# Turning the next pair's rows with VectorE's 32x32 block transpose in place of TensorE's

### What does this kernel compute?

```python
z_l = jnp.einsum('bnd,ed->bne', h, W_lang)
z_g = jnp.einsum('bnd,ed->bne', h, W_grav)
v = jnp.einsum('bnd,ed->bne', h, W_V)
zn = z_l / jnp.maximum(jnp.linalg.norm(z_l, axis=-1, keepdims=True), EPS)
A_l = jnp.maximum(jnp.einsum('bnd,bmd->bnm', zn, zn), 0.0) * not_eye
A_g = jnp.exp(-d2 / (2.0 * sigma * sigma)) * not_eye      # d2: squared distances of the rows of z_g
K = w_l * row_stochastic(A_l, adj) + (1.0 - w_l) * row_stochastic(A_g, adj)
out = jnp.einsum('bnm,bmd->bnd', K, v) @ W_O.T
x = layernorm(h + out)
```

### What was edited?

The pair's rows are no longer loaded as rows. Four DMAs, one for each quarter of the partitions, load them in runs of 32 floats (128 bytes), so that `x_tr` holds blocks of 32 by 32 at the places where their transposes belong. VectorE transposes each block in place, four instructions of 128x512 for a pair; ScalarE takes the high half from `x_tr` in SBUF, and VectorE the low half. The items `t0` to `t3` leave TensorE's list and the ring of banks. The next load waits for the last low half (`xT_ready`); `l0` waits for the same semaphore. On VectorE the block transposes of the next pair stand ahead of the first diagonals of the gram matrices.

```diff
+BLOCK = 32
+def pair_blocks(out, pair, b, quarter):
+    return out.rearrange("(g s) (i b) (t q a) -> g q b t (s i) a", s=b, b=BLOCK, q=P // BLOCK, a=BLOCK)[pair, quarter]
...
-        self.x_tr = sb("x_tr", [P, self.BATCHES * C // P, D])
+        self.x_tr = sb("x_tr", [P, D // P, self.BATCHES * C])
...
+    def load_blocks(self, sp, pair):
+        for quarter in range(P // BLOCK):
+            rows = slice(BLOCK * quarter, BLOCK * (quarter + 1))
+            sp.dma_start(self.x_tr[rows].rearrange("p t (i a) -> p t i a", a=BLOCK),
+                         pair_blocks(self.out, pair, self.BATCHES, quarter)).then_inc(self.xtr_loaded, 16)
...
-            sp.dma_start(self.x_tr[:], pair_chunks(self.out, 0, self.BATCHES)).then_inc(self.xtr_loaded, 16)
+            self.load_blocks(sp, 0)
...
-FULL = ("t0", "t1", "t2", "r0", "t3", "v0", "r1", "v1", "h0", "v2", "v3", "h1",
+FULL = ("r0", "v0", "r1", "v1", "h0", "v2", "v3", "h1",
...
-                    sp.wait_ge(ring_free, order.filled("t3"))
-                    sp.dma_start(x_tr[:], pair_rows(following)).then_inc(xtr_loaded, 16)
+                    sp.wait_ge(xT_ready, ND * u + 2 * ND)
+                    operands.load_blocks(sp, following)
...
+            def x_high(u, par, t):                       # ScalarE
+                act.wait_ge(xT_raw, ND * u + ND + t + 1)
+                nc.scalar.activation(xT2[1 - par][:, HI, t], x_tr[:, t], ACT.Copy).then_inc(xT_hi, 1)
...
+                x_highs(0)
                 halves_out(0, 0)
-                highs("t0")
+                x_highs(1)
                 halves_out(0, 1)
-                highs("t1", "t2")
+                x_highs(2)
                 halves_out(1, 0)
                 exps(0)
-                highs("t3")
+                x_highs(3)
...
+            def x_transposed(u, par, t):                 # VectorE
+                dve.wait_ge(xtr_loaded, BLOCK_LOADS * u + 2 * BLOCK_LOADS)
+                nc.vector.transpose(x_tr[:, t], x_tr[:, t]).then_inc(xT_raw, 1)
+            def x_low(u, par, t):
+                dve.wait_ge(xT_hi, ND * u + ND + t + 1)
+                nc.vector.tensor_tensor(xT2[1 - par][:, LO, t], x_tr[:, t], xT2[1 - par][:, HI, t].bitcast(F32),
+                                        ALU.subtract).then_inc(xT_ready, 1)
...
+                x_transposes(0, 1)
                 diagonals(0, 0)
-                lows("t0")
+                x_transposes(2, 3)
+                x_lows(0)
                 diagonals(0, 1)
                 squares(0)
-                lows("t1", "t2")
+                x_lows(1, 2)
                 diagonals(1, 0)
                 cosines(0)
-                lows("t3")
+                x_lows(3)
...
-            def transpose_x(order, name):                # TensorE
-                bank, t = claim(order, name), int(name[1])
-                for i in range(BC):
-                    ins = nc.tensor.transpose(ring[:, bank, i * P:(i + 1) * P], x_tr[:, i, t * P:(t + 1) * P], ident[:])
-                ins.then_inc(ring_full, 1)
...
                 half_gram(0, 0)
-                x_chunks(0)
                 half_gram(0, 1)
-                x_chunks(1, 2)
                 half_gram(1, 0)
                 column_norms(0)
                 add_transposed(0)
-                x_chunks(3)
                 half_gram(1, 1)
```

More of the change, by code:

```diff
@@ L726 @@
 BANKS = 4
-OPENING = ("a0", "a1", "a2", "a3", "t0", "t1", "t2", "t3", "b0", "b1", "b2", "b3",
+OPENING = ("a0", "a1", "a2", "a3", "b0", "b1", "b2", "b3",
            "l0", "l2", "l1", "l3", "g0", "g2", "g1", "g3")
 ATTEND = ("r0", "v0", "r1", "v1", "h0", "v2", "v3", "h1")
-FULL = ("t0", "t1", "t2", "r0", "t3", "v0", "r1", "v1", "h0", "v2", "v3", "h1",
+FULL = ("r0", "v0", "r1", "v1", "h0", "v2", "v3", "h1",
         "k0", "l0", "k1", "l2", "k2", "l1", "k3", "l3", "g0", "g2", "g1", "g3")
-TURNOVER = ("t0", "t1", "t2", "r0", "t3", "v0", "r1", "v1", "h0", "v2", "v3", "h1",
+TURNOVER = ("r0", "v0", "r1", "v1", "h0", "v2", "v3", "h1",
             "a0", "a1", "a2", "a3", "b0", "b1", "b2", "b3",
@@ L840, in kernel_similarity_layers @@
         first_vo = sem("first_vo")
+        xT_raw = sem("xT_raw")
+        xT_hi = sem("xT_hi")
+        xT_ready = sem("xT_ready")
         gram_full = sem("gram_full")
@@ L866, in kernel_similarity_layers @@
         START = 1
+        BLOCK_LOADS = 16 * (P // BLOCK)
         LAST = PAIRS - 1
@@ L886, in target @@
             i = int(name[1])
-            if name[0] == "t":
-                return xT2[1 - par][:, HI, i], xT2[1 - par][:, LO, i]
             if name[0] in "lg":
@@ L900, in _ @@
         def _(sp):
-            sp.wait_ge(ring_free, FIRST.filled("t3"))
-            sp.dma_start(x_tr[:], pair_rows(1)).then_inc(xtr_loaded, 16)
+            sp.wait_ge(xT_ready, ND)
+            operands.load_blocks(sp, 1)
             sp.wait_ge(ring_free, FIRST.filled("b3"))
@@ L929, in _ @@
             sp.wait_ge(y_stored, START + 16 * B * LAYERS * PAIRS)
-            sp.wait_ge(xtr_loaded, 16 * LAYERS * PAIRS)
+            sp.wait_ge(xtr_loaded, BLOCK_LOADS * LAYERS * PAIRS)
         @block.gpsimd
@@ L969, in layer_scalars @@
                 nc.scalar.activation(inv_s2[:], small[:, 1:2], ACT.Exp, scale=-2.0).then_inc(scalar_exp, 1)
+            def x_high(u, par, t):
+                act.wait_ge(xT_raw, ND * u + ND + t + 1)
+                nc.scalar.activation(xT2[1 - par][:, HI, t], x_tr[:, t], ACT.Copy).then_inc(xT_hi, 1)
             layer_scalars(0)
+            for t in range(ND):
+                x_high(-1, 1, t)
             act.wait_ge(wvo_full, 1)
@@ L1009, in normalise, with x_highs @@
                                              scale=rstd[:, i:i + 1]).then_inc(y_ready, 1)
+                def x_highs(*chunks):
+                    if "l0" in names:
+                        for t in chunks:
+                            x_high(u, par, t)
+                x_highs(0)
                 halves_out(0, 0)
-                highs("t0")
+                x_highs(1)
                 halves_out(0, 1)
-                highs("t1", "t2")
+                x_highs(2)
                 halves_out(1, 0)
                 exps(0)
-                highs("t3")
+                x_highs(3)
                 halves_out(1, 1)
@@ L1080, in layer_scalars @@
                 nc.vector.tensor_copy(small[:, 5:6], inv_s2[:]).then_inc(coef_ready, 1)
+            def x_transposed(u, par, t):
[5 more added lines that the diff above has]
+                                        ALU.subtract).then_inc(xT_ready, 1)
             dve.wait_ge(consts_loaded, 48)
             layer_scalars(0)
+            for t in range(ND):
+                x_transposed(-1, 1, t)
             for c in range(NC):
@@ L1091, in _ @@
                                     ALU.subtract).then_inc(first_vo, 1)
+            for t in range(ND):
+                x_low(-1, 1, t)
             for name in OPENING:
@@ L1196, in row_moments, with x_transposes, x_lows @@
                     nc.vector.tensor_scalar(nmean[:, of], mv[:, of, 0], -1.0, None, ALU.mult).then_inc(ve_ready, 1)
+                def x_transposes(*chunks):
+                    if "l0" in names:
+                        for t in chunks:
+                            x_transposed(u, par, t)
+                def x_lows(*chunks):
+                    if "l0" in names:
+                        for t in chunks:
+                            x_low(u, par, t)
+                x_transposes(0, 1)
                 diagonals(0, 0)
-                lows("t0")
+                x_transposes(2, 3)
+                x_lows(0)
                 diagonals(0, 1)
                 squares(0)
-                lows("t1", "t2")
+                x_lows(1, 2)
                 diagonals(1, 0)
                 cosines(0)
-                lows("t3")
+                x_lows(3)
                 gaussians(0)
@@ L1269, in half_products @@
                         ins.then_inc(ring_full, 1)
[L1270 to L1273, removed]
             def projection(order, name, par):
@@ L1278, in projection @@
                 product(order, name, lambda h, k: w[:, h, k, j * P:(j + 1) * P], lambda h, k: xT2[1 - par][:, h, k],
-                        COLUMNS[j], "t3", "ab"["lg".index(name[0])] + "3")
+                        COLUMNS[j], "ab"["lg".index(name[0])] + "3")
             half_products(FIRST, 0)
-            for name in OPENING[12:]:
+            pe.wait_ge(xT_ready, ND)
+            for name in OPENING[8:]:
                 projection(FIRST, name, 1)
@@ L1286, in turn @@
                 order = order_of(u, names, layer)
[L1288 to L1293, removed]
                 def projections(*wanted):
@@ L1297, in projections @@
                         if name in names:
+                            if name == "l0":
+                                pe.wait_ge(xT_ready, ND * u + 2 * ND)
                             projection(order, name, par)
```

### What did one profiled run look like?

The page is one execution under the profiler, slowest core; times in us unless marked ns, Lnnn a source line. Parts: engine busy times, 40 slices in busy tenths (PEclk is TensorE's granted clock), DMA queues, the critical chain, the costliest instruction groups (busy, mean ns, idle before and its releaser), DMA issues.

```text
span 2024.0 us, 33916 instructions
## 1 busy us (share of the span) xinstructions
PE 1976.0 (98%) x10560; PEld 1671.2 (83%) x10560; DVE 1361.4 (67%) x4168; ACT 930.8 (46%) x1898; POOL 469.6 (23%) x493
## 2 busy tenths in 40 slices
PE   6999999999999999999999999999999999999998
PEld 5888888886888888888888888788888888888886
DVE  6888888886566666666666665566666656666665
ACT  4777777775333343333333433333334334333333
POOL 4877878783000000000000000000000000000000
PEclk9999999999999999999999999999999999999999
DMA  2223333352311212112111121211121221121111
GB/s 85 105 101 117 104 114 104 114 189 87 104 63 62 73 68 81 68 62 83 62 62 62 64 71 54 104 63 63 62 73 62 74 82 62 63 82 63 62 42 63
DMA packets 82900, 161.04 MB, mean 80 GB/s; under 512 B 4203, under 2 KB 4971, under 8 KB 82828
## 3 DMA queue, kind: packets, MB, share of 16 engines
q1 hardware_dynamic: 82828, 160.26, 22.7%
HBM read 109.91 MB, written 50.33 MB: 79 GB/s over the span
## 4 chain that ended last, share of the span: by engine, by line
issue 70%; POOL 5%; POOLq 0%; ACT 0%; ACTq 0%
POOL l_rstd L945 2%; POOL l_rn L941 2%; POOL l_nmr L947 0%; POOLq L937 0%; POOLq L944 0%; POOLq L946 0%; POOLq L940 0%; ACT l_s L1008 0%; ACTq L775 0%; POOL l_expo L934 0%; POOL l_unread L936 0%; POOLq L113 0%
## 5 line engine op out<-in xcount | busy, mean ns | idle before, releaser
L1308 PE MATMUL wide<-l_uT,l_xT 128*128 128x512 f32 x1536 | 380.1, 397 | 0.0
L1248 PE MATMUL l_ring<-l_wvo,l_xT 128*128 128x512 f32 x1536 | 371.2, 394 | 0.0
L1248 PEld LDWEIGHTS l_ring<-l_wvo,l_xT 128*128 128x128 f32 x1536 | 283.8, 188 | 56.4
L1308 PEld LDWEIGHTS wide<-l_uT,l_xT 128*128 128x128 f32 x1536 | 281.6, 188 | 55.7 <-issue 0.5
L1048 DVE TENSOR_TENSOR l_uT<-l_ring,l_uT 128x512 fp32r<-128x512 f32 x256 | 177.0, 691 | 206.7 <-ACT l_uT L954 206.0
L954 ACT ACTIVATE l_uT<-l_ring 128x512 fp32r<-128x512 f32 x256 | 152.5, 596 | 329.7 <-PE l_ring L1248 329.7
L1248 PE MATMUL l_ring<-l_xT,l_wl 128*128 128x512 f32 x960 | 238.9, 390 | 0.0
L1248 PE MATMUL l_ring<-l_xT,l_wg 128*128 128x512 f32 x960 | 222.8, 389 | 0.0
L945 POOL TENSOR_TENSOR l_rstd<-l_ve,l_expo 128x2 f32<-128x2 f32 x64 | 44.1, 690 | 757.3 <-DVE l_nmean L1196 757.3
L1248 PEld LDWEIGHTS l_ring<-l_xT,l_wl 128*128 128x128 f32 x960 | 180.3, 188 | 38.3
L1248 PEld LDWEIGHTS l_ring<-l_xT,l_wg 128*128 128x128 f32 x960 | 180.2, 188 | 37.4
(11 more groups left out here) (139 smaller groups left out, 3016.4 us busy)
## 6 DMA issues: line engine op xcount, KB each, us to landing
l_x_tr<-out_x SPq DMA_DIRECT2D x32, 1024.0 KB, 5.4
l_x_res<-out_x SPq DMA_DIRECT2D x32, 1024.0 KB, 5.4
out_x<-l_s SPq DMA_DIRECT2D x64, 512.0 KB, 2.8
a_x_in<-in_x SPq DMA_DIRECT2D x32, 512.0 KB, 3.3
a_x_res<-in_x SPq DMA_DIRECT2D x32, 512.0 KB, 3.3
out_x<-a_yout SPq DMA_DIRECT2D x32, 512.0 KB, 2.8
l_stage_a<-in_wl SPq DMA_DIRECT2D x2, 1024.0 KB, 7.8
l_stage_b<-in_wg SPq DMA_DIRECT2D x2, 1024.0 KB, 10.9
```

The source lines that it names most:

```text
L1248: ins = nc.tensor.matmul(ring[:, bank], lhs(l, k), rhs(r, k), start=(n == 0), stop=(n == 3 * len(ks) - 1))
L1308: ins = nc.tensor.matmul(gram[:, i], xT2[par][:, l, k, i * P:(i + 1) * P], uT2[:, r, k, :, b * C:(b + 1) * C], start=(n == 0), stop=(n == ...
```

### How fast was the old version?

| | |
|---|---|
| time, median of 3 runs | 2027.93 us (2027.58 to 2028.88) |
| the profiled execution: time, span | 2025.83 us, 2024.0 us |
| granted TensorE clock | 0.997 of full speed |
| TensorE matmuls / weight loads, busy | 98% / 83% of the span |
| VectorE, ScalarE, GpSimd, busy | 67%, 46%, 23% |
| DMA, mean rate over the span | 80 GB/s |

### What did the forecast say?

The prediction took TensorE, its weight loads almost without gaps, to bound the kernel in the 32 turns of the two similarity layers. It summed 2028 - 64 (transposes removed) + 6 (moved waits) = 1970 us, range 1956 to 2035.

### Did it help?

Run time went up by 0.93%.

The changed kernel takes 2046.85 us (2045.95 to 2047.88), the kernel before 2027.76 us in the same comparison: a ratio of 1.0093, 95% interval 1.0076 to 1.0111. It is slower by 19 us.

What follows compares the result with a forecast made beforehand.

Steps and rivals of the forecast that it cites:

- Fewer TensorE instructions: Similarity layers' 32 turns: TensorE loses its row transposes, some 2.0 us a turn, about 64 us over 31 turns and the opening.
- The opening, counted as a 32nd turn: Start of the similarity layers: claimed to save TensorE some 2.0 us like each of the 31 turns, within about 64 us.
- the predicted 64 - 6 = 58 us: Similarity layers: about 64 us of TensorE transposes saved, less 6 us allowed for moved waits.
- Four block transposes: VectorE, each turn: 128x512 transposes at 0.69 us each, 2.8 us a turn, filling idle time ahead of the gram products' ends.
- The load: Each turn's 8192 packets of 128 bytes: 20 to 45 ns each expected, against 59 ns available, so landing in time.
- The way to the slower side: Each turn's load: 89 ns a packet whatever its size, 46 us, turns about 13 us longer, about 2430 us; slower 0.27.
- I allow 0.2 us a turn, 6 us in all, for waits that this moves: Similarity layers' turns: allowance for waits moved by VectorE's added block transposes, 0.2 us a turn, 6 us in all.
- VectorE's idle as room: VectorE in each turn: its idle time ahead of the gram products' ends was to take 2.8 us of block transposes.

### Why was the prediction wrong?

The prediction was 1970 us and faster; measured were 2046.85 us and slower than before.

The main cause of the measured outcome: the change moved both of VectorE's layer loops to places in its program where every jump back stalls, and at the same time took away the slack in which such a stall had been hidden. VectorE's list is one loop for each layer, two turns to a pass. With nothing changed but where these loops begin (64 memsets executed once, far ahead of them), the changed kernel took 1969.32 us instead of 2046.85 us, VectorE's idles at the jumps (68.0 us) vanished, TensorE's waits for the row norms fell from 56.4 to 0.7 us, and the packets of the queue that brings instructions from 79 to 20.

Point by point:

- Fewer TensorE instructions, 2.0 us a turn and 64 us in all: nearly right. A turn went from 45.8 to 44.0 us, 1.8 us, which is 57 us for 31 turns. The opening, counted as a 32nd turn, gained nothing: the first gram product began at 530.31 us before and at 532.67 us in the changed kernel without stalls, 2.4 us later. With both kernels shifted by 64 instructions, so that no loop stalls in either, the change is worth 54.1 us (2023.42 to 1969.32 us), close to the predicted 64 - 6 = 58 us.
- That the changed kernel without stalls comes within 1 us of the predicted 1970 us is in part luck: the opening lost 2.4 us where 2 us were counted as gained, and the stalls of the kernel before, about 3.5 us that stood in no term, are gone as well.
- Four block transposes at an estimated 0.69 us: right, they took 0.67 to 0.72 us.
- The load: a packet of 128 bytes was put at 20 to 45 ns and came to some 12 ns; it never mattered. The way to the slower side that the prediction named, a load of 46 us in every turn, did not happen; the DMA engines were done within 9 us of the issue.
- "I allow 0.2 us a turn, 6 us in all, for waits that this moves": this is the step that failed. The waits cost 77.5 us and not 6, nearly all of it in twelve turns. About 56 us is TensorE waiting. The rest is the clock: after such a wait the granted clock fell to 0.50, and the two groups of products that take 3.49 us at full clock took 4.75 to 6.22 us, over the twelve turns 21 us more.
- What the sum left out: VectorE's loop has a price at each jump, and that price depends on where the loop lies. The trace of the kernel before held five idles of 4.0 to 4.3 us of VectorE, released by nothing, every second turn of the second layer, and an instruction queue of 49 packets. The prediction took VectorE's idle as room.
- What made the price so high: slack. The rows, from the timelines of one turn without a stall in the kernel before and of one in the changed kernel (VectorE's first diagonal, GpSimd's root of the norms, TensorE's first use of it):

```profile
1175.02 0.29 DVE L1110 CUSTOM_DVE_ANT_0 l_picked<-wide,ident 128x128 f32<-128x128 f32 x1 [1.40 <-PE wide L1308]
...
1179.02 0.69 POOL L941 TENSOR_TENSOR l_rn<-l_sqm,l_expo 128x2 f32<-128x2 f32 x1 [11.86 <-DVE l_sqm L1122]
...
1181.40 0.36 PEld L1332 LDWEIGHTS l_ring<-ident,l_rn 128*128 128x128 f32 x2
```

```profile
1182.64 0.29 DVE L1154 CUSTOM_DVE_ANT_0 l_picked<-wide,ident 128x128 f32<-128x128 f32 x1 [0.19 <-PE wide L1350]
...
1186.16 1.06 POOL L957 TENSOR_TENSOR l_rn<-l_sqm,l_expo 128x2 f32<-128x2 f32 x1 [11.37 <-DVE l_sqm L1166]
...
1187.66 0.36 PEld L1374 LDWEIGHTS l_ring<-ident,l_rn 128*128 128x128 f32 x2
```

In the kernel before, the root of the norms was ready at 1179.71 and used at 1181.40, 1.7 us later, and VectorE idled 1.4 us before the first diagonal; a stall of 4.2 us shrank to waits under 1 us. In the changed kernel the gram products run without a break, VectorE has 2.6 us of transposes among the diagonals, and the norms were ready at 1187.22 and used at 1187.66, 0.4 us later; 0.37 us of the slack that is gone is the root itself, 1.06 us long and no longer 0.69. With a shift of 20 instructions that makes both its loops stall too, the kernel before lost 25.7 us (2049.14 against 2023.42 us without stalls), the changed kernel 77.5 us.

The compiled programs fit this throughout. By the count there, the loops begin at places 187 and 205 of a block of 256 before (291 instructions long), and at 191 and 227 after (301 long). If the program is loaded 21 to 28 instructions further on than it is counted, then in all six kernels (each of the two unshifted, the one before shifted by 20 and by 64, the changed one by 32 and by 64), twelve loops, exactly those stall that reach into a third block. With 27 or 28 the edge of the next block also lies, to within one instruction, where VectorE idles a second time: behind the first diagonal in the second layer of the kernel before shifted by 20, behind the first two transposes in the first layer of the changed kernel shifted by 32, and, in the second layer of the unshifted changed kernel, ahead of the first transpose, where there is a single idle of 6.8 us. The Trainium skill, "Runtime: NRT & Kernel Launch", section "Instruction fetch mechanics", states blocks of 256 of which most engines hold two; the traces agree in which loops stall, and they add the price, 4 to 7 us a jump.

### What carries over to other kernels?

VectorE's loops of 291 and 301 instructions paid at every jump in some places of the program and nothing in others, so an unrelated edit can switch that price on or off by moving a loop: here a shift of 20 instructions made the old kernel 1.1% slower, and one of 64 made the new one 3.8% faster than unshifted. Before an edit is judged, look for idles that nothing released, once in each loop pass, and at the packets of the instruction queue, and compare the versions with the loops in a good place. A critical engine that is packed more tightly loses the slack that hid the stalls of the others, so a stall that was nearly free can become the largest cost: stalls at all twelve jumps cost the old kernel 25.7 us and the new one 77.5 us.

### What did the runs show of the hardware that had not been expected?

- At a jump back that stalls, VectorE idled 3.9 to 4.9 us; where the second idle of 1.0 to 2.2 us a few instructions on falls together with it, 6.7 to 6.9 us. A layer whose six jumps stall adds some 30 packets of about 8 KB to the instruction queue: 20, 49 or 50, and 79 packets for none, one and two such layers.
- A load of 1 MB in runs of 128 bytes kept the 16 DMA engines busy for some 6.7 us (shares of the stretches from 1192 to 1200), at 12 to 13 ns a packet; in runs of 2 KB it was 3.5 us (0.73 and 1.03 of the two stretches from 1186 to 1190 in the kernel before). So it cost about twice as much for sixteen times the packets.
- In the changed kernel TensorE's granted clock fell after each of the twelve stalls, whose waits were some 3.4 us in the first layer and up to 5.9 us in the second; around one of 5.76 us it was at 0.50 to 0.56 from 1398 to 1404.
- GpSimd's root of two columns took 0.69 us alone and 1.06 to 1.08 us where VectorE subtracted from SBUF at the same time. That the one slows the other was not tested.
